# Weight loads moved to the sync queue and given out in steps, layer norm one tile per group, scan rows stored by GpSimd

### What is the reference?

```python
xn = _layernorm(x, axis=-1)                       # x: 8 x 4096 x 1024, f32
# gated linear scan
g, v, d = xn @ Wg + bg, xn @ Wv + bv, xn @ Wd + bd
x_scan, a = sigmoid(g) * tanh(v), 0.001 + 0.998 * sigmoid(d)
h = linear_scan(x_scan, a)                        # h[t] = a[t] * h[t-1] + x_scan[t]
# feed-forward with quantized weights and activations
wq(w) = clip(round(w * s), -1, 1) / s             # s = 1 / mean(abs(w)), over the whole matrix
aq(x) = clip(round(x * t), -128, 127) / t         # t = 127 / max(abs(x)), one for each token
gate, up = silu(aq(xn) @ wq(w_gate).T), aq(xn) @ wq(w_up).T      # 4096 wide
out = x + h + aq(gate * up) @ wq(w_down).T
```

### Which lines change?

The weight loads, `load_wa` and `load_visit`, go from GpSimd's queue to SyncE's, and the stores of the scan's rows go the other way. `loads` gives out at most two loads in a call, and only into slots whose last visit had been given out before the call before it. The plan of the visits has another order and other slots. `mean_scales` of the first two matrices comes three groups after `mean_sum` instead of one (for the third, sl 23 instead of 21), with four first visits to the up matrix put between the two passes over gate, where there were two. A block's layer norm is given out one tile in each of the groups 0 to 3, with the load of the next x tile right behind it, and the statistics one tile in each of the groups 4 to 7; before, it was two tiles in each of two groups, all four loads in group 2, and the statistics in groups 6 and 7. All second visits to the down matrix begin on ScalarE. Rows of the down matrix are packed as 4 pieces of 512 values and not as 8 of 256.

```diff
         def load_wa(t):
-            wa_full[t] = pool.dma(WL[t % 8], lambda e, o=wa_stage[t % 8], i_=d_wa[t]:
+            wa_full[t] = sp.dma(WL[t % 8], lambda e, o=wa_stage[t % 8], i_=d_wa[t]:
...
         for u in range(16):
             put(0, 0, u, (u + 4) % 8, keep=u >= 10)
-        put(1, 0, 4, 4)
-        put(1, 0, 5, 5)
+        for u in range(4, 8):
+            put(1, 0, u, 4 + u % 2)
         for u in range(10, 16):
             put(0, 1, u, (u + 4) % 8, load=False)
-        for u in range(8):
+        for u in range(6):
             put(0, 1, u, (u + 4) % 8)
-        for u in range(6, 16):
-            put(1, 0, u, u % 8)
-        for u in range(4):
+        for u in range(8, 16):
+            put(1, 0, u, (u + 2) % 8)
+        for u in (2, 3, 0, 1):
             put(1, 0, u, u, keep=True)
-        for u in range(8, 10):
-            put(0, 1, u, (u + 4) % 8)
-        for u in range(16):
-            put(1, 1, u, u % 4, load=u >= 4)
+        for u in range(6, 10):
+            put(0, 1, u, u - 2)
+        for u in (2, 3, 0, 1):
+            put(1, 1, u, u, load=False)
+        for u in range(4, 16):
+            put(1, 1, u, (u + 2) % 4)
...
         def load_visit(v):
...
-            v_full[slot] = pool.dma(UL[slot], lambda e: e.dma_start(
+            v_full[slot] = sp.dma(UL[slot], lambda e: e.dma_start(
...
         def loads(last):
-            while nv["load"] < min(last, len(plan)):
+            n = 0
+            while nv["load"] < min(last, len(plan)) and n < 2:
                 v = nv["load"]
+                n += plan[v][4]
                 if plan[v][4]:
-                    if any(plan[w][3] == plan[v][3] for w in range(nv["done"], v)):
-                        return
+                    if any(plan[w][3] == plan[v][3] for w in range(min(nv["before"], v), v)):
+                        break
                     load_visit(v)
                 nv["load"] += 1
+            nv["before"] = nv["done"]
...
-            if v % 3 == 0 or (mat < 2 and v % 3 == 1):
+            if mat < 2 and v % 3 < 2:
...
-        pool.need([x_full[1]])
         load_wa_to(8)
...
-                h_free[hj] = h_stored[(b, m)] = sp.dma(
+                h_free[hj] = h_stored[(b, m)] = pool.dma(
                     HS[hj], lambda e, o=d_hT[b, m], i=hx[hj]: e.dma_start(out=o, in_=i[:]), carry_tok[m])
...
-                late = 3 if b == 0 else 0
+                norms = [(2 * m - 6, 2 * m - 5) if m in (3, 4) else (), (m,) if m < 4 else ()][b > 0]
+                new = [(2 * m - 12, 2 * m - 11) if m in (6, 7) else (), (m - 4,) if m > 3 else ()][b > 0]
...
-                if b + 1 < NB and m - late in (0, 1):
-                    for j in (2 * (m - late), 2 * (m - late) + 1):
+                for j in norms:
+                    if b + 1 < NB:
                         norm(4 * (b + 1) + j, j)
-                if m - late == 2:
-                    for j in range(4 if b + 2 < NB else 2 if b + 2 == NB else 0):
+                    if b + 2 < NB or (b + 2 == NB and j < 2):
                         load_x((4 * (b + 2) if b + 2 < NB else 0) + j, j)
...
-                    if mat in mean_tok and mat not in sc_done and s == mean_tok[mat][0] + 1:
+                    if mat in mean_tok and mat not in sc_done and s == mean_tok[mat][0] + 3:
                         mean_scales(mat, mean_bcast(mat, mean_tok[mat][1]))
                 if s >= 5:
-                    loads(n_p1[1] + 16)
+                    loads(64)
...
-                    visits_to(64 + (sl + 1) * 16 // 20 if sl < 20 else 80 + max(0, sl - 21) * 16 // 18)
+                    visits_to(64 + (sl + 1) * 16 // 19 if sl < 19 else 80 + max(0, sl - 23))
                 if sl == 20:
                     mw = mean_sum(2)
-                if sl == 21:
+                if sl == 23:
                     mean_scales(2, mean_bcast(2, mw))
```

More of the change, by code:

```diff
@@ L88, in build_program @@
     d_wa = nc.dram_tensor("wattn", [24, 2, 128, 512], F32, kind="ExternalInput").ap()
-    d_w = [nc.dram_tensor(n, [16, k, 128, 2048 // k], F32, kind="ExternalInput").ap()
-           for n, k in (("wgate", 4), ("wup", 4), ("wdown", 8))]
+    d_w = [nc.dram_tensor(n, [16, 4, 128, 512], F32, kind="ExternalInput").ap() for n in ("wgate", "wup", "wdown")]
     d_bias = nc.dram_tensor("biasT", [128, 24], F32, kind="ExternalInput").ap()
@@ L311, in build_program @@
         for u in range(6, 16):
-            put(2, 1, u, 8 + (u - 2) % 4)
+            put(2, 1, u, u - 4 if u < 8 else 8 + u % 4)
         n_p1 = [max(v for v, p in enumerate(plan) if p[0] == mat and not p[1]) + 1 for mat in range(3)]
@@ L320, in build_program @@
         junk_done = [None, None]
-        nv = {"load": 0, "done": 0}
+        nv = {"load": 0, "done": 0, "before": 0}
         def load_visit(v):
             mat, _, u, slot, _, _ = plan[v]
-            k = 8 if mat == 2 else 4
-            v_full[slot] = pool.dma(UL[slot], lambda e: e.dma_start(
-                out=slot32[slot][:].rearrange("p (a c) -> p a c", a=k), in_=d_w[mat][u].rearrange("a p c -> p a c")),
+            v_full[slot] = sp.dma(UL[slot], lambda e: e.dma_start(
+                out=slot32[slot][:].rearrange("p (a c) -> p a c", a=4), in_=d_w[mat][u].rearrange("a p c -> p a c")),
                                     *slot_free.get(slot, ()))
         def loads(last):
-            while nv["load"] < min(last, len(plan)):
+            n = 0
+            while nv["load"] < min(last, len(plan)) and n < 2:
                 v = nv["load"]
+                n += plan[v][4]
                 if plan[v][4]:
-                    if any(plan[w][3] == plan[v][3] for w in range(nv["done"], v)):
-                        return
+                    if any(plan[w][3] == plan[v][3] for w in range(min(nv["before"], v), v)):
+                        break
                     load_visit(v)
                 nv["load"] += 1
+            nv["before"] = nv["done"]
         def visit(v):
@@ L377, in visits_to @@
                     return
-                loads(nv["done"] + 1)
+                if nv["load"] <= nv["done"]:
+                    nv["before"] = nv["done"]
+                    loads(nv["done"] + 1)
                 visit(nv["done"])
@@ L535, in build_program @@
                     newton(1)
-                if b + 1 < NB and m - late in (0, 1):
-                    for j in (2 * (m - late), 2 * (m - late) + 1):
+                for j in norms:
+                    if b + 1 < NB:
                         norm(4 * (b + 1) + j, j)
-                if m - late == 2:
-                    for j in range(4 if b + 2 < NB else 2 if b + 2 == NB else 0):
+                    if b + 2 < NB or (b + 2 == NB and j < 2):
                         load_x((4 * (b + 2) if b + 2 < NB else 0) + j, j)
-                if b + 2 < NB and m in (6, 7):
-                    for j in (2 * m - 12, 2 * m - 11):
+                if b + 2 < NB:
+                    for j in new:
                         stats(4 * (b + 2) + j, j)
@@ L553, in build_program @@
                         mean_tok[mat] = [s, mean_sum(mat)]
-                    if mat in mean_tok and mat not in sc_done and s == mean_tok[mat][0] + 1:
+                    if mat in mean_tok and mat not in sc_done and s == mean_tok[mat][0] + 3:
                         mean_scales(mat, mean_bcast(mat, mean_tok[mat][1]))
                 if s >= 5:
-                    loads(n_p1[1] + 16)
+                    loads(64)
                 if s >= 7:
-                    visits_to((s - 6) * 64 // 56)
+                    visits_to(min((s - 6) * 64 // 56, 64))
                 if s == 57:
@@ L635, in fill @@
                 return q_done[(i, pc, 1)]
-            free = [down_done[(b - 2, 7)]] if b >= 2 else [attn_done] if b == 0 else \
-                [slot_free[k][0] for k in range(8, 12)]
+            free = [down_done[(b - 2, 7)]] if b >= 2 else [attn_done] if b == 0 else slot_free[8 + pc]
             tok = turn(fill, qT[b % 2][:, pc * 8:(pc + 1) * 8, t * 128:(t + 1) * 128], *free)
@@ L824, in gate_up @@
         return np.ascontiguousarray(w.transpose(0, 2, 3, 4, 1)).reshape(16, 4, 128, 512)
-    wd = np.asarray(L0_ffn_w_down, f).reshape(8, 128, 2, 8, 2, 128)
-    wd = np.ascontiguousarray(wd.transpose(0, 2, 3, 5, 4, 1)).reshape(16, 8, 128, 256)
+    wd = np.asarray(L0_ffn_w_down, f).reshape(8, 128, 2, 4, 4, 128)
+    wd = np.ascontiguousarray(wd.transpose(0, 2, 3, 5, 4, 1)).reshape(16, 4, 128, 512)
     cst = np.zeros((128, 4), f)
```

### What did one profiled run look like?

The page is one execution under the profiler, slowest core; times in us unless marked ns, Lnnn a source line. Parts: engine busy times, 40 slices in busy tenths (PEclk is TensorE's granted clock), DMA queues, the critical chain, the costliest instruction groups (busy, mean ns, idle before and its releaser), DMA issues.

```text
span 1879.5 us, 22619 instructions; the slowest of 8 cores (1824.5 to 1879.5 us)
## 1 busy us (share of the span) xinstructions
PE 1693.2 (90%) x7686; PEld 757.7 (40%) x7686; DVE 981.5 (52%) x1522; ACT 663.6 (35%) x803; POOL 203.8 (11%) x316
## 2 busy tenths in 40 slices
PE   2658897789878869999999999999999999999988
PEld 1223343334333334444444444444444444444433
DVE  3533687388636844455454545455545455454432
ACT  1436654566655532222222222232222222222210
POOL 2201011001300101010000001010000100100012
PEclk9869999889989989999999999999999999999999
DMA  8999588948993963343444334336443433552243
GB/s 231 298 194 246 196 227 188 324 130 290 274 251 69 221 97 90 79 90 75 99 85 87 87 73 90 73 90 94 80 90 79 90 73 78 98 89 67 62 79 106
DMA packets 263201, 251.15 MB, mean 134 GB/s; under 512 B 210224, under 2 KB 210352, under 8 KB 263088
## 3 DMA queue, kind: packets, MB, share of 16 engines
q0 software_dynamic: 41472, 148.93, 28.1%
q1 hardware_dynamic: 221184, 100.70, 27.7%
q10 hardware_dynamic: 432, 0.08, 0.0%
HBM read 165.75 MB, written 33.57 MB: 106 GB/s over the span
## 4 chain that ended last, share of the span: by engine, by line
PE 69%; DMA 12%; DVE 8%; issue 4%; SPq 3%; ACT 3%; DVEq 0%; POOL 0%; ACTq 0%; POOLq 0%
PE pb L588 44%; PE pb L688 23%; DMA scr_hT<-hx 3%; PE pb L495 2%; DMA xqT<-tr 2%; DMA xnT<-tr 2%; DMA xin<-x 2%; SPq L210 2%; DVE hx L517 2%; DMA slot<-wup 2%; DVE slot L364 1%; ACT junk L349 1%; DVE sg L515 1%; DMA qT<-tr 1%; DVE bn L229 1%
## 5 line engine op out<-in xcount | busy, mean ns | idle before, releaser
L588 PE MATMUL pb<-Wgq,xqT 128*128 128x512 fp8e4 x2048 | 488.4, 382 | 39.1 <-DMA xqT<-tr 35.2
L588 PE MATMUL pb<-Wuq,xqT 128*128 128x512 fp8e4 x2048 | 484.7, 380 | 0.0
L495 PE MATMUL pb<-xnT,Wa 128*128 128x512 bf16 x1536 | 357.1, 397 | 114.0 <-DMA xnT<-tr 71.6
L688 PE MATMUL pb<-qT,Wdq 128*128 128x512 bf16 x2048 | 452.9, 380 | 6.3 <-DMA qT<-tr 6.3
L606 DVE SCALAR_TENSOR_TENSOR H<-pb,dx,H 128x512 f32<-128x512 f32 x256 | 191.7, 750 | 387.4 <-PE pb L588 322.6
L598 ACT ACTIVATE H<-pb,dx 128x512 f32<-128x512 f32 x256 | 174.1, 684 | 610.7 <-PE pb L588 518.5
L588 PEld LDWEIGHTS pb<-Wgq,xqT 128*128 128x128 bf16 x2048 | 200.8, 98 | 285.5 <-issue 49.0
L688 PEld LDWEIGHTS pb<-qT,Wdq 128*128 128x128 fp8e4 x2048 | 200.8, 98 | 249.4 <-issue 8.9
L588 PEld LDWEIGHTS pb<-Wuq,xqT 128*128 128x128 bf16 x2048 | 200.7, 98 | 243.0 <-issue 2.6
L495 PEld LDWEIGHTS pb<-xnT,Wa 128*128 128x128 bf16 x1536 | 154.8, 102 | 315.1 <-issue 151.4
L625 ACT ACTIVATE H<-H,cst,q_s 128x1024 f32<-128x1024 f32 x128 | 154.4, 1231 | 124.8 <-DVE q_s L621 124.8
(11 more groups left out here) (60 smaller groups left out, 814.5 us busy)
## 6 DMA issues: line engine op xcount, KB each, us to landing
xin<-x SPq DMA_DIRECT2D x64, 512.0 KB, 6.6
slot<-wup POOLq DMA_DIRECT2D x28, 1024.0 KB, 11.9
slot<-wgate POOLq DMA_DIRECT2D x26, 1024.0 KB, 20.5
slot<-wdown POOLq DMA_DIRECT2D x26, 1024.0 KB, 14.6
scr_hT<-hx SPq DMA_DIRECT2D x64, 256.0 KB, 7.0
hx<-scr_hT POOLq DMA_DIRECT2D x64, 256.0 KB, 3.3
hx<-xT POOLq DMA_DIRECT2D x64, 256.0 KB, 3.5
out<-hx POOLq DMA_DIRECT2D x64, 256.0 KB, 3.0
```

Of the source, the lines that this page charges most:

```text
L495: return e.matmul(o, l, r, start=(k == 0), stop=(k == 7))
L588: return e.matmul(o, l, r, start=(k == 0), stop=(k == 7))
L688: return e.matmul(o, l, r, start=(c == 0), stop=(c == 31))
```

### How long did it take before?

| | before |
|---|---|
| median of 3 runs | 1881.3 us (1870.13 to 1887.39) |
| the profiled execution's own time | 1881.32 us |
| its span, slowest of 8 cores (fastest) | 1879.5 us (1824.5) |
| PE busy | 1693.2 us, 90% |
| DVE / ACT / POOL busy | 981.5 / 663.6 / 203.8 us |
| PE busy, 0 to 60 us | 25.77 us |
| PE busy, 60 to 120 us | 22.57 us |
| PE busy, 720 to 900 us | 180.00 us |
| granted TensorE clock, mean of the slowest core | 0.963 |

### What did the forecast say?

TensorE has no gap from 720 us on, so only earlier waits count: 18.2 us (scales), 18 (transposes) and 11 (activations) make 47 us, less 24 given back, 23 off 1881.3: 1858 us, 8 times in 10 between 1828 and 1896.

### What happened to the run time?

Run time went down by 3.1%.

The changed kernel takes 1821.58 us at the median (1817.86 to 1824.51, 4 runs) and the kernel before 1881.3 us (1870.13 to 1887.39, 3 runs). The ratio is 0.969, with a 95% interval of 0.963 to 0.975: 3.1% faster, some 60 us where 23 us were forecast. The profiled execution took 1821.20 us, with a span of 1819.7 us on its slowest core, core 5; before, the slowest was core 0 with 1879.5 us. So the spans differ by 59.8 us. Core against core the gain is of the same size: the median of the eight spans falls from 1858.9 to 1809.8 us.

What follows compares the result with a forecast made beforehand.

Steps and rivals of the forecast that it cites:

- The step that failed: In the first 720 us: transposes now queue with weight loads and land later behind two loads; about 24 us given back.
- 35.2 us untouched: First feed-forward tiles: TensorE's waits for turned tiles, without slack there, left as they are at 35.2 us.
- half of 37.4 us: Scan's transposes at the turns of the blocks: row stores leave the queue, norm spread over four groups; 18 us gained.
- The scale's 18.2 us: TensorE's three waits for a scale: asked for two groups later, first visits fill the gap; all 18.2 us gained.
- The 11 us of TensorE's waits for `sg`: Scan: row stores in their own queue take half of TensorE's 23.2 us of waits for activations, 11 us gained.
- the give-back: Shared queue of transposes and loads: about 24 us returned from the gain, a little over one landing of a load.

### Why the prediction missed by more than half of the gain

**The main cause.** The kernel became 3.1% faster mainly because the weight loads went into the queue that the transposes use. In the kernel before, GpSimd's queue held a backlog of 1 MB loads beside SyncE's transposes (the DMAs that turn a tile for TensorE), and a transpose took up to 35.1 us from issue to landing; now it takes 18.0 us at most, and TensorE's waits for turned tiles fall, from 52.5 to 13.6 us on average beyond the start. With only the queues of loads and row stores swapped in the kernel before, the ratio was 0.970 (0.963 to 0.977), against 0.969 for the whole change. With only the queues put back in the changed kernel, the cores of one die took 1855.2 to 1875.4 us, and those of the kernel before 1851.4 to 1879.5 us. With the loads in a third queue, ScalarE's, the kernel took 1882.35 us beside 1881.41 us of the kernel before. One queue also keeps fewer loads on their way (0.95 MB on average when a scan transpose was issued, 1.7 MB before), but at a like backlog transposes landed sooner too. The rest of the change isn't without worth, but only together with the swap: on one chip the swap alone won 54 us, and the changed kernel without the steps in which it hands out loads 65 us.

**The step that failed** is the one that put a price on the shared queue. The prediction said that a transpose that finds two loads in front of it lands later, and gave back 24 us for that. It had the sign wrong. It compared a transpose in a queue of its own with one behind loads, as if the loads did not touch the first. That a transpose behind loads lands later is so: with under 1 MB of loads on their way a transpose in the loads' own queue landed after 4.0 to 4.6 us on average (by kernel), with 2 to 3 MB after 5.8 to 11.1 us and with 5 MB or more after 16.4 to 17.2 us. But in a queue of its own, beside as many loads in another one, it took 12.3 to 17.3 us and 23.8 to 24.9 us. The profile counts both queues on the same 16 DMA engines: in the kernel before, packets of the loads' queue took 46.9% of their time and those of the transposes' queue 34.5%. The likely reading is that behind the loads of its own queue a transpose waits for those ahead of it and then runs through, and that beside the loads of another queue it shares the engines all the way; the landing times fit it and don't show it by themselves. No part of the 24 us was given back by transposes.

**The same step left 35.2 us untouched**, TensorE's waits for the transposes of the first feed-forward tiles. On the slowest core they fell to 0.9 us, the largest single item of the result. The queue swap alone takes half of them (17.4 us left). The other half goes to the steps in which loads are handed out, at most two in a call: with these steps taken out of the changed kernel the waits were 13.8 us, though the waits for `sg` (ScalarE's sigmoid in the scan) shrank instead, from 22.8 to 3.8 us, and the time didn't rise (ratio 0.965, 0.958 to 0.972).

**The waits for the scan's transposes** beyond the start were to fall by half of 37.4 us, since the row stores left the queue. They did fall by about half, to 18.0 us, but not for that reason: that this term came out right is luck. With only the stores put back beside the loads they were 8.0 us; with only the queues of loads and stores swapped, none. It was the loads. The spread of the norm over four groups, which was counted as a help here, costs some: with the norm put back these waits were 0.1 us on average, not 11.9 us. Its use is elsewhere, in ScalarE's lateness: with the norm put back TensorE waited 46.2 us for `sg` on the slowest core, not 22.8 us, and the kernel took 1833.6 to 1837.8 us.

**The scale's 18.2 us** were taken in full, and the waits are gone. What they are worth in time isn't settled: with the scales asked for early again, 11.5 us of the waits came back and the wait for `sg` was shorter by 9.7 us, in 1831.5 and 1843.7 us.

**The 11 us of TensorE's waits for `sg`** did not come: 23.2 us before, 22.8 us after. The scan no longer waits for its row stores (35.0 us before, none after), and ScalarE's waits for the scan fell with it, from 92.1 to 36.2 us; but TensorE, which now waits less for transposes, waits as long as before for ScalarE. That it only gets to these waits sooner is argued: where TensorE waited over 60 us for the scan's transposes, with the queues put back or the loads issued by ScalarE, it waited just 1 to 6 us for `sg`. Nor did it take a queue of their own to free the scan of its stores: with the queues of the kernel before and the new order of the program it waited 2.5 us for them.

**The sum.** Forecast were 47 us of gain and 24 us of loss; the spans differ by 59.8 us. On the slowest cores the waits changed by 23.1 us for the scan's transposes (3.7 of them at the start), 34.3 for those of the feed-forward, 18.2 for the scales, 3.5 for `Wa` (the scan's weights) and 0.4 for `sg`, 79.5 us in all; against that, 20.3 us more for `H` (the first feed-forward pass's results, taken over by ScalarE and VectorE) and 2.6 for `th` (ScalarE's tanh), which leaves 56.6 us. A loss of that size did come, but at the evacuation of the feed-forward's first tiles by ScalarE and VectorE, which also make the visits there, and not in the transposes; that those two engines were hidden behind the late transposes before is argued, not tested. The range, 1828 to 1896 us, was too high by 6 us, mainly because the give-back was built into its middle: without it the forecast had been 1834 us.

**Why a separate queue is bad for a transpose** stays open in part. In the first 720 us of the kernel before, the 61 transposes of its core made nearly all of the 68224 packets under 512 B, some 1118 each, or 70 on each of 16 engines. The loads' queue had 25888 packets in 46.9% of the time of 16 engines, 0.21 us each. If every small packet lets one of those go first, a transpose takes some 15 us more, and two in a row 29 us. This is an estimate from those rows. It fits the longest landing of that core, 33.3 us against 3.0 us for the shortest. But one run speaks against its size: ScalarE's queue made packets that took half as long (49200 in 46.5%, 0.11 us each), and yet beside 2 to 3 MB of such loads a transpose took 16.9 us on average (12.3 and 17.3 us beside GpSimd's, in two kernels) and beside 3 to 5 MB 23.0 us (15.0 and 19.7 us), with TensorE's waits no shorter. A price for each packet doesn't come out of these rows. Nor are small packets the whole of it, since VectorE's waits for the x tiles, 512 KB each, fell as well (42.8 to 18.6 us on the slowest cores). The rule that it supposes is in the Trainium skill, "DMA: Bandwidth & Descriptors", section "Queues, rings and completion order": a DMA engine takes turns between the queues that have work for it, a packet at a time. By that section a packet there holds 9 to 17 descriptors as a rule, and no run here shows whether the packets that the profile counts are these. That landings are longer beside a second queue agrees with taking turns; how they depend on the packets isn't shown.

The Trainium skill, in the same page "DMA: Bandwidth & Descriptors", section "Issuing engines are not separate DMA queues", says that issuing from several engines saves only the sequencer's time. Here the measurement goes further: which engine issued the loads moved the kernel by 3%, for the worse where there were more queues.

### What carries over to other kernels?

Where small transfers have a deadline and large ones a backlog, try both in one queue before giving the small ones their own; here that was worth nearly the whole gain, though SyncE stood for long at its waits. Read the landing times (minimum, median, maximum) of the urgent transfers first, and whether a second queue is full meanwhile; a separate queue was no fast lane here. And a wait that is taken away at one engine is worth what the next one in the line allows: here the limits on loads only changed what TensorE waited for.

### What did the runs show of the hardware?

- A backlog in either of the two other queues slowed transposes, not only in GpSimd's. A core's longest landing of a scan transpose was 25.2 to 35.1 us beside loads in GpSimd's queue and 23.2 to 26.9 us beside loads in ScalarE's; with loads in the same queue it was 9.3 to 18.7 us.
- At a like backlog the difference stays: with 2 to 3 MB of loads on their way a transpose took 12.3 to 17.3 us on average (by kernel) in a queue beside theirs and 5.8 to 11.1 us in the same one, with 5 MB or more 23.8 to 24.9 us and 16.4 to 17.2 us.
- SyncE was held for long without harm to the transposes that it issued later. With the row stores back in its queue it stood 209.8 us at their line, and TensorE waited 8.0 us for the scan's transposes beyond the start.
- The loads themselves lost nothing in SyncE's queue: at the median those of gate took 15.7 us to land (20.5 us from GpSimd's), those of the down matrix 11.1 us (14.6) and those of the up matrix 12.1 us (11.9), at almost the same share of busy DMA engines (the two large queues of each kernel together took 81.4% of 16 engines in the first 720 us before, 78.9% after).
